# One register load of four block numbers for DVE's sums, in place of one load each, in a four-layer graph network on one core

**Profile.** One profiled execution on the slowest core, in us unless ns is written; L12 is line 12 of the kernel. 1 busy time (PEld: TensorE's weight loads), 2 busy tenths in 40 slices (PEclk: granted clock), 3 DMA queues, 4 the chain that ended last, 5 costly groups with the idle time before them and its releaser, 6 DMA issues. The chain is left out here.

```text
span 4989.0 us, 58439 instructions
## 1 busy us (share of the span) xinstructions
PE 2362.4 (47%) x8656; PEld 1762.4 (35%) x8656; DVE 2321.5 (47%) x8869; ACT 1195.2 (24%) x4280; POOL 3336.1 (67%) x3424
## 2 busy tenths in 40 slices
PE   6344444444067667766634444444440344444444
PEld 6343333343033333333433333333320333333333
DVE  3333333335366666666742222222393455555555
ACT  1222222232066666666600000000050000000000
POOL 5577777772577777777047777777506777777773
PEclk6555555555578888888855555555585555555555
DMA  5222222222322222222112222122303222222222
GB/s 135 84 55 55 55 55 55 55 55 31 102 55 55 55 56 54 55 54 54 9 43 53 53 53 53 53 53 53 50 11 103 52 54 54 54 54 54 54 54 37
DMA packets 145248, 277.84 MB, mean 56 GB/s; under 512 B 59594, under 2 KB 86419, under 8 KB 143771
## 3 DMA queue, kind: packets, MB, share of 16 engines
q0 software_dynamic: 111296, 232.59, 21.1%
q1 hardware_dynamic: 33626, 42.41, 2.9%
HBM read 253.61 MB, written 21.96 MB: 55 GB/s over the span
## 5 line engine op out<-in xcount | busy, mean ns | idle before, releaser
L447 POOL DMA_INDIRECT gath<-table,idx_ring x1536 | 1485.6, 967 | 492.1 <-issue 438.1
L447 POOL DMA_INDIRECT A<-table,idx_ring x1536 | 1487.8, 969 | 468.0 <-issue 433.3
L835 PE MATMUL ps<-weighted,onehot 128*128 128x133 f32 (+2 forms) x4160 | 1168.0, 452 | 501.4 <-DVE onehot L588 275.2
L758 DVE TENSOR_TENSOR A<-A,ps 128x133 f32 (+3 forms) x1664 | 596.2, 358 | 1210.6 <-PE ps L835 599.0
L835 PEld LDWEIGHTS ps<-weighted,onehot 128*128 128x128 f32 x4160 | 898.7, 296 | 715.1 <-issue 437.3
L588 DVE TENSOR_SCALAR onehot<-iota_row,dst_step 128x128 f32<-128x128 f32 x2932 | 650.8, 293 | 88.2 <-issue 79.4
L540 ACT COPY weighted<-weights 128x20 f32<-128x20 f32 (+2 forms) x520 | 110.3, 212 | 1575.3 <-PE ps L835 1573.2
L835 PE MATMUL ps<-gath,onehot 128*128 128x128 f32 x832 | 213.2, 438 | 327.7 <-DMA gath<-table,idx_ring 275.5
L835 PE MATMUL ps<-A,onehot 128*128 128x128 f32 x832 | 212.8, 437 | 313.7 <-DMA A<-table,idx_ring 290.1
L835 PE MATMUL ps<-a_edge,wbuf 128*128 128x390 f32 x624 | 314.4, 655 | 82.1 <-DVE A L758 79.1
L248 POOL DMA_INDIRECT gath<-table,idx_step x128 | 151.8, 1186 | 271.0 <-SPq L429 168.2
(11 more groups left out here) (366 smaller groups left out, 2728.0 us busy)
## 6 DMA issues: line engine op xcount, KB each, us to landing
gath<-table,idx_ring POOLq DMA_INDIRECT x1536
A<-table,idx_ring POOLq DMA_INDIRECT x1536, 2.5
A<-seeds SPq DMA_DIRECT2D x2, 3136.0 KB
edge_rows<-A SPq DMA_DIRECT2D x2, 3136.0 KB, 10.2
A<-in_edge_attr_dram SPq DMA_DIRECT2D x2, 2744.0 KB
borders_all<-runs SPq DMA_DIRECT2D x52, 64.0 KB, 1.8
seeds<-hs SPq DMA_DIRECT2D x2, 1600.0 KB, 7.0
gath<-table,idx_step POOLq DMA_INDIRECT x128
```

The costliest lines, as they stand in the source:

```text
L447: pool.indirect_dma_start(ring[q][:, s, 0:width], None, table, bass.IndirectOffsetOnAxis(ap=idx_ring[:, q, s:s + 1], axis=0)).then_inc(row ...
L758: dve.tensor_tensor(a, a, ps[:, (h % DEPTH) * GPH + g, 0:W], ALU.add).then_inc(flushed, 1)
L835: mm = pe.matmul(ps[:, (h % DEPTH) * GPH + j // GROUP, 0:W], hots[s], rhs, start=(j % GROUP == 0), stop=(j % GROUP == GROUP - 1))
```

**Old kernel.**

- time, median of 3 (lowest to highest): 4986.02 us (4981.82 to 4989.39)
- profiled execution: its own time, span: 4990.75 us, 4989.0 us
- mean granted clock of TensorE: 0.6
- busy: Pool: 3336.1 us (67%), 3,424 instructions
- busy: PE: 2362.4 us (47%)
- busy: DVE: 2321.5 us (47%), 8,869 instructions
- busy: ACT: 1195.2 us (24%)

**Task.**

```python
def _segment_sum(src, seg, n):
    return jax.ops.segment_sum(src, seg, n)
...
# layer 0
a = ex / denom[dst]
m = h[src] * a[:, None]
h_new = jax.ops.segment_sum(m, dst, num_segments=N)
...
# layer 1, three heads
msg = attn[:, :, None] * xp[row2]
agg = jax.ops.segment_sum(msg, col2, num_segments=n)
...
# layer 2
agg = jax.ops.segment_sum(h[src] * norm, dst, num_segments=N) + b[k]
...
# layer 3, eight heads
msg = p[src] * att[:, :, None]
out = jax.ops.segment_sum(msg, tgt, num_segments=N)
```

**Patch.** A helper `four_blocks` reads the block numbers of the four groups of two hands with one load of four words into four registers. It is called at every even hand; the two sums of that hand and the two of the next take their block from the list. The one load for each sum in `group_block` goes; `scale_acc` keeps its own.

```diff
+                    def four_blocks(i, h):
+                        first = i * (BODY // GROUP) + h * GPH
+                        cols = blk_reg[0:1, first:first + 2 * GPH] if isinstance(first, int) else blk_reg[0:1, bass.ds(first, 2 * GPH)]
+                        return nc.values_load_multi_w_load_instructions(cols, engines=[mybir.EngineType.DVE], min_val=0, max_val=NB - 1)[1]
+
                     def weigh(i, q, h):
...
                             hot(i, ahead)
                             if h == 0 and L != 2:
                                 scale_acc(i)
+                            if h % 2 == 0:
+                                blocks = four_blocks(i, h)
                             for g in range(GPH):
-                                b = group_block(i, h * GPH + g)
+                                b = blocks[h % 2 * GPH + g]
                                 a = acc[:, bass.ds(b, 1), :].rearrange("p o w -> p (o w)")
```

**Effect.** The kernel needs nearly the same time, 0.34% more.

The changed kernel took 5,001.48 us (median of 10 runs, 4,995.52 to 5,008.56), the one before 4,983.93 us in the same comparison (4,979.01 to 4,991.40): ratio 1.0034, 95% interval 1.0024 to 1.0043. It is about 17.5 us slower. The profiled execution took 5,008.56 us, the longest of the ten; its span is 5,006.4 us, 17.4 us over the span of before, whose profiled execution (4,990.75 us) was likewise about 7 us over its median.

What follows compares the result with a forecast made beforehand. Pool's 3,072 gathers, 1.28 us each, were taken to set the pace, 3,933 us of a 4,989 us span. From 4,986 us, 5 us saved in the drains gave 4,981 us, 8 times in 10 between 4,966 and 4,993 us.

Steps and rivals of the forecast that it cites:

- Pool sets the pace: Where the change acts, Pool starts 3,072 gathers one by one: 3,933 us of a 4,989 us span, idle nearly all issue.
- the pauses between a hand's two sums: On DVE, 452.3 us in 798 cases, 0.57 us each; most should go, but off the path in steady work.
- the drains: Layer ends after the last gathers are issued: 4 us saved in the last layer, less in three others, together 5 us.
- some 12 hands at 0.3 to 0.4 us: In the last layer's drain, time saved before each hand's second sum, estimated to give 4 us.
- Pool's 1.28 us a gather: Pool's busy and idle time per gather, 5.1 us a hand of four; DVE never really held Pool back.
- the strongest way to slower: Four-word load costs far more, or bunched DVE work stretches Pool's gathers: 8 ns each, about 25 us, 5,011 us.
- all ways to slower: The whole kernel comes out slower, beyond the 0.2% bound: chance 0.11, against 0.63 within and 0.26 faster.

**Why the prediction was wrong.**

**The main cause.** The change is slower because Pool's gathers, which set the pace, got 17.5 us longer together (2,973.4 to 2,990.9 us, for 3,072 gathers, 5.7 ns each), and the span grew by 17.4 us. (In a second profile of the kernel before they took 2,976.4 us, so the difference is 14.5 to 17.5 us.) They stretch, that is, take longer than the usual 944 ns, while DVE works through back-to-back operations from SBUF to SBUF, mostly one-hots, by up to 1.1 us in layer 1 (layers are numbered 0 to 3), depending on where in a gather these operations begin; with 1,248 register loads gone, DVE's operations begin elsewhere. With the one-hot's operand moved to PSUM in both kernels, what the gathers of the first three layers take over 944 ns each fell from 26.9 us (before) and 40.4 us (changed) to 6.5 and 3.5 us, and the two kernels came within 1.0010 of each other, in place of 1.0034. That accounts for 13.5 of the 17.5 us. The other 4.0 us are in the last layer, layer 3, where DVE also scales the whole accumulator once a body; which of its operations cost them was not tested.

**That Pool sets the pace, by issue between gathers: right.** Idle time before the two groups of gathers stayed at 492.3 and 468.1 us.

**That the pauses between a hand's two sums go and give no time in steady work: right.** The 452.3 us that DVE's second sums had waited left the list, and DVE waited 195 us longer for PE. But their going also moved the one-hots against the gathers, which the prediction left out of its sum.

**That the drains, the ends of the layers once their last gathers are issued, give 5 us back: too large.** From the last gather's start to the last sum's end the four layers took 40.2, 55.4, 12.2 and 43.1 us, and then 40.7, 55.8, 11.6 and 40.8 us: 2.0 us less together. The last layer gave 2.3 us, where some 12 hands at 0.3 to 0.4 us were forecast to give 4: in the kernel before only seven hands of that drain had 0.2 us or more ahead of the second sum, 3.6 us in all, and the other second sums already followed 0.14 us behind the first. The second sum now follows the first at once, but the four range checks come in a row ahead of the first, where the wait for issue rose to 1.11 us a case (221.2 us in 199) from 0.41 us.

**The step that failed** is that Pool's 1.28 us a gather would stay what it was, since DVE never made Pool wait. It grew by 5.7 ns a gather. Waits show only the time between gathers. DVE's hold on Pool is inside them, as longer busy time. The prediction named this as the strongest way to slower, with 8 ns a gather and 25 us; 5.7 ns and 17.5 us were measured. It had that mechanism right, but left it out of its sum, gave all ways to slower a chance of 0.11, and a range that ended at 4,993 us, though the gathers of before already ran from 939 to over 2,600 ns and were 73 us over 3,072 times 944 ns.

**What stays open.** Where DVE's operations begin was shown to matter hand by hand: 0.9 us of delay in one hand of layer 1, in the kernel before, raised what the gathers beside it took over 944 ns by 316 ns a body (a round of 32 gathers) and lowered it beside the next hand by 329, with no change in the total time (1.0002). In layer 2 the way is plain: 181 of 193 runs of one-hots now begin during a gather, where 124 of 191 had begun in the pause between two; that layer gave 1.3 of the 17.5 us. Why layer 1, with 11.2 us, comes out higher, and not lower, was not settled. The rival, that the four-word load itself costs the time, fits two totals (added to the kernel before it cost 1.0035, and placed ahead of the one-hots in the changed kernel it gave 1.0041), but there the drains grew by 14.4 and 14.1 us, and the gathers by 5.9 and by nothing (2.2 us less), which is not what the change did. That the load ahead of the sums delays DVE in the drains of those two kernels is likely, but was not tested.

**What to carry to other kernels.**

Where Pool's indirect gathers set the pace, look at the spread of their duration, not only at their waits: here 73 us of 2,973 lay over the usual duration, 24 of them went when one operand of DVE's one-hots moved to PSUM, and a change of DVE's timing alone moved that part by up to 11 us in one layer. Taking an operand of DVE's frequent SBUF-to-SBUF operations from PSUM cost 47 ns an operation here and made the kernel before 0.29% faster (0.9961 to 0.9981), about 15 us, where the removal of three loads in four had been forecast to give 5. Time saved on an engine that waits anyway counted only in the drains, here 2.0 us of 150.9 us.

**What the runs showed of the hardware.**

- A gather of 944 ns took up to 2.78 us beside DVE's scaling of 3,400 columns (1.98 us) and its neighbours, and up to 2.07 us in layer 1, where the operations beside it were two weighings and four one-hots in a row (0.25 to 0.27 us each).
- With the one-hot's operand in PSUM, where a one-hot takes 340 ns in place of 293, none of layer 2's 768 gathers took over 954 ns in either kernel; with it in SBUF the longest took 1,023 and 1,045 ns.
- A register load of four words from SBUF took 344 ns, one of a single word 304 ns, but each word's range check took 183 to 190 ns and 23 ns more, which loading four at once does not save.
